# First group of two fused attention layers: four scores in a row, turns and copies at other units

**Profile.** How to read it: one execution, slowest core, us unless ns; L and a number is a source line. 1 busy time by engine, 2 the same in 40 slices (tenths; PEclk the granted TensorE clock), 3 DMA queues, 4 the chain that set the end, 5 groups by cost and what they waited for, 6 DMA issues and landing times.

```text
span 577.9 us, 10382 instructions
## 1 busy us (share of the span) xinstructions
PE 449.4 (78%) x3466; PEld 351.7 (61%) x3466; DVE 414.3 (72%) x1134; ACT 323.2 (56%) x741; POOL 144.2 (25%) x135
## 2 busy tenths in 40 slices
PE   1579979898589693766885886798688888999696
PEld 1356657566357573544654564565577777787686
DVE  7467857587857888758758847777478898884644
ACT  1567959689352224745954955785444726628320
POOL 5000100001520123122033032110262643533600
PEclk9879989899597997688987977899877999999889
DMA  7502111112000000010111110110000000000001
GB/s 201 180 20 55 39 37 39 32 46 50 6 14 2 1 19 19 19 37 18 39 34 22 33 23 9 27 38 20 0 2 0 1 2 19 1 2 18 2 0 37
DMA packets 24522, 16.80 MB, mean 29 GB/s; under 512 B 4128, under 2 KB 22176, under 8 KB 24352
## 3 DMA queue, kind: packets, MB, share of 16 engines
q1 hardware_dynamic: 24480, 16.26, 11.3%
HBM read 6.82 MB, written 1.05 MB: 14 GB/s over the span
## 4 chain that ended last, share of the span: by engine, by line
PE 45%; DVE 29%; ACT 14%; issue 9%; POOL 2%; ACTq 0%; DVEq 0%; POOLq 0%
PE bank L697 6%; PE bank L899 4%; PE bank L741 3%; PE bank L712 3%; PE bank L726 3%; PE bank L750 3%; PE bank L724 3%; DVE XH L1184 2%; PE bank L685 2%; ACT P L1011 2%; PE bank L684 2%; PE bank L843 2%; ACT KT L999 2%; PE bank L845 2%; DVE TH L1599 2%
## 5 line engine op out<-in xcount | busy, mean ns | idle before, releaser
L1303 DVE TENSOR_REDUCE negm<-bank 128x4 bf16<-128x512 f32 x128 | 87.3, 687 | 19.3 <-PE bank L712 17.5
L1011 ACT ACTIVATE P<-bank 128x512 f32<-128x512 f32 x128 | 77.2, 604 | 24.7 <-PE bank L726 23.6
L712 PE MATMUL bank<-KD,QT 128*128 128x512 f32 x128 | 69.2, 547 | 13.7 <-DVE negm L1303 8.3
L697 PE MATMUL bank<-ident,QK 128*128 128x128 f32 x256 | 42.7, 322 | 38.6 <-DVE QK L1195 23.3
L726 PE MATMUL bank<-QD,KT 128*128 128x512 f32 x128 | 65.0, 508 | 0.0
L697 PEld LDWEIGHTS bank<-ident,QK 128*128 128x128 f32 x256 | 34.9, 166 | 47.1 <-DVE QK L1195 27.0
L724 PE MATMUL bank<-MT,sel 128*128 128x128 bf16 x512 | 54.5, 232 | 0.0
L843 PE MATMUL bank<-wqkv_hi,QK 128*128 128x384 f32 x128 | 49.4, 386 | 2.9 <-DVE wide L1481 2.5
L557 POOL TENSOR_TENSOR rstd<-vpe,mhalf 128x4 f32<-128x4 f32 x16 | 16.2, 1012 | 139.1 <-DVE vpe L1178 139.1
L845 PE MATMUL bank<-wqkv_hi,QK 128*128 128x384 f32 x128 | 46.3, 362 | 0.0
L844 PE MATMUL bank<-wqkv_lo,QK 128*128 128x384 f32 x128 | 46.0, 360 | 0.0
(11 more groups left out here) (198 smaller groups left out, 1055.8 us busy)
## 6 DMA issues: line engine op xcount, KB each, us to landing
QD<-QT SPq DMA_DIRECT2D x128, 64.0 KB, 2.1
CT<-ctx_dram SPq DMA_DIRECT2D x8, 256.0 KB, 3.3
wide<-wqkv_dram SPq DMA_DIRECT2D x1, 1536.0 KB, 6.6
X<-x_dram SPq DMA_DIRECT2D x4, 256.0 KB, 5.4
out_dram<-X SPq DMA_DIRECT2D x4, 256.0 KB, 2.0
wmo<-wmo_dram SPq DMA_DIRECT2D x1, 512.0 KB, 6.9
wkv<-wkv_dram SPq DMA_DIRECT2D x2, 128.0 KB, 3.5
HT<-wg_dram SPq DMA_DIRECT2D x1, 192.0 KB, 5.6
```

The costliest lines, as they stand in the source:

```text
L697: i = nc.tensor.transpose(bank[SIDE[w]][:, t * S:(t + 1) * S], QK4[:, s, w, 4 * t:4 * t + 4].rearrange("p h a d -> p (h a d)"), ident[:])
L712: nc.tensor.matmul(bank[S_BANK[n % 2]][:], QT[:, s, t, :], KD[:, s % 2, t].rearrange("p j k -> p (j k)"), start=True, stop=True).then_inc( ...
L1011: nc.scalar.activation(P[:, n % PRING, :], bank[ST_BANK[n % 2]][:], ACT.Exp, scale=SCORE_SCALE)\
L1303: V_.tensor_reduce(negm[:, s, 4 * t:4 * t + 4], bank[S_BANK[n % 2]][:].rearrange("p (j k) -> p j k", j=4), AX, ALU.max, negate=True).then_ ...
```

**Old kernel.**

- median of 3 runs: 580.22 us (579.16 to 580.79)
- profiled execution: 579.68 us, span 577.9 us
- PE busy: 449.4 us (78%)
- PEld busy: 351.7 us (61%)
- DVE busy: 414.3 us (72%)
- ACT busy: 323.2 us (56%)
- POOL busy: 144.2 us (25%)
- chain that ended last: PE 45%, DVE 29%, ACT 14%, issue 9%, POOL 2%

**Task.**

```python
def reference(x, ctx, ...):
    x = x + xattn0(layernorm(x), ctx)      # softmax(q k^T / sqrt(8)) v, then Wo
    x = x + ffn0(layernorm(x))             # silu(x Wg) * (x Wu), then Wd
    x = x + xattn1(layernorm(x), ctx)      # q, k: layernorm over each head; rope(q)
    x = x + moe_attention1(layernorm(x))   # 16 experts' q, k, v mixed, causal attention
    return x
```

**Patch.** Three things change, all in the first group of each attention. `first_steps` issues scores 0 to 3 there and no longer scores 4 and 5, and the first turn of the maxima (`step_mt`) comes at unit 14 as before. In the group's own units 0 and 1, the second score matmul comes first and two scores follow it (4 and 5, then 6 and 7); from unit 2 on the order is the old one. The first group's turns, splits and copies take their units from a table of its own, FIRST: the turns of samples 1, 2 and 3 go from units 10, 14 and 17 (layer 1: 10, 13 and 16) to 13, 16 and 17.

```diff
@@ core
-                step_scores(of(n + AHEAD), of(n))
+                if isinstance(g, int) and g == 0 and n < AHEAD - TILES:
+                    step_scores(None, of(n))
+                    for unit in (2 * n + TILES, 2 * n + TILES + 1):
+                        step_scores(of(unit), None)
+                else:
+                    step_scores(of(n + AHEAD), of(n))
@@ tables
+        FIRST = (dict(WHEN[0], project=(2, 3, 4, 5), lo=(2, 3, 4, 5), turn=(6, 13, 16, 17), move1=(6, 13, 16, 17),
+                      move2=(6, 13, 16, 18), move3=(6, 13, 16, 18)),
+                 dict(WHEN[1], lo=(5, 8, 15, 15), turn=(6, 13, 16, 17), move_q=(6, 13, 16, 17), move1=(6, 13, 16, 17),
+                      move2=(6, 13, 16, 18), move3=(6, 13, 16, 18), hi=(5, 8, 15, 15)))
@@ side_steps
-                for name, when in WHEN[layer].items():
+                table = FIRST[layer] if isinstance(group, int) and group == 0 else WHEN[layer]
+                for name, when in table.items():
@@ first_steps
-                if ahead >= 0 and step_scores:
-                    if (n + 2) % TILES == 0 and n + 2 >= UNITS:
-                        step_mt(0, 0)
+                if step_scores and 0 <= ahead < TILES:
                     step_scores((0, ahead), None)
+                if step_scores and ahead == TILES:
+                    step_mt(0, 0)
```

**Forecast.** The prediction took a TensorE-ScalarE ping-pong over the two side banks as the bound, not scores or exponentials. Layer 0's 1.6 us plus layer 1's 1.5 made 3.1 us, giving 583.3 us, range 580.0 to 586.3.

**Effect.** The edit cost 0.87% of the run time.

The changed kernel takes 583.45 us (582.93 to 583.58) against 579.69 us (578.38 to 580.79) for the kernel before: ratio 1.0087, interval 1.0049 to 1.0125. It is slower, by 0.9%. (579.69 us is the median of four runs of the kernel before; the first three gave 580.22.) The profiled execution took 583.35 us with a span of 581.6 us, 3.7 us more than before.

What follows compares the result with a forecast made beforehand.

Steps and rivals of the forecast that it cites:

- What bounds the stage: First groups: a ping-pong between TensorE and ScalarE over two side banks; five copies of about 0.58 us before the next turn.
- Layer 0's term: Layer 0's first group: second turn 2.4 us later, about 0.8 us given back by exponentials, XT copy 1.6 us later.
- Layer 1's term: Layer 1's first group: second turn behind four scores, nothing given back, copy 1.5 to 2 us later, 1.5 summed.
- both delays last to the end: Behind both layers' XT copies the order of work is the old one, so the whole 3.1 us should remain.
- The strongest rival: Earlier first exponential carries through, 2.2 us in layer 0 and about 1.4 in layer 1: 576.6 us; faster 0.13.
- The remark that the clock is low at first and denser scores could raise it sooner: First group: transposes take 1.94 us at first, 1.07 later; denser scores could save under a microsecond per turn.

**Why the prediction was right, and where its sizes were off.**

**The main cause.** The changed kernel is slower, 583.45 against 579.69 us (ratio 1.0087), because it lengthens the chain of turn, five copies, next turn that the side banks force on TensorE and ScalarE in each attention's first group. The second turn starts behind four scores instead of one, and the third is pushed behind it. With the change in layer 0 alone, whose first turn ran at the same clock as before, the stretch from the first turn to the copy that opens the next group was 21.08 us against 19.47: 1.61 us. With only the second turn late and the third at its old unit (and the new order of the scores), the same stretch was 2.38 us longer than before, TensorE idled 3.13 us for the copies, and the kernel took 584.05 us (ratio 1.0114). In layer 1, where the copy came 2.43 us later, the new units also put the last two samples' splits between the second turn's copies and the third turn.

The starts of the second and third turn and of that copy, in us from the first turn in layer 0 and from ScalarE's first split in layer 1:

| kernel | layer 0: second, third, copy | layer 1: second, third, copy |
|---|---|---|
| before | 4.26, 9.33, 19.47 | 8.35, 14.19, 24.85 |
| changed | 7.26, 12.63, 22.25 | 10.14, 16.49, 27.28 |
| changed in layer 0 only | 6.09, 11.47, 21.08 | 8.36, 14.19, 24.85 |
| new order of the scores only | 4.26, 9.33, 18.59 | 8.36, 14.20, 26.24 |
| new scores, second turn late | 6.09, 11.13, 21.85 | 10.16, 15.20, 26.19 |
| changed, second turn back | 4.26, 10.87, 20.44 | 8.35, 15.00, 24.89 |
| changed, layer 1's splits back | 6.09, 11.47, 21.08 | 10.15, 15.19, 24.62 |

A turn took from 1.03 to 1.97 us, by TensorE's clock, and that shifts what stands behind it. The largest such differences are the changed kernel's first turn in layer 0 (1.94 against 1.07) and third in layer 1 (1.97 against 1.07), and the third in layer 0 with the new scores only (1.07 against 1.94).

**What bounds the stage** was named rightly: copies of 0.58 us each stand between two turns, and the fourth turn is released by the copy KT before and after. In layer 1 ScalarE makes a sixth copy, QT, for each turn.

**Layer 0's term** was 2.4 us lost at the second turn and 0.8 us given back by exponentials that fall into ScalarE's waits, net 1.6 us. The net came out at 1.61 us, in two traces, but its two parts did not come out, so the agreement is partly luck. The second turn started 1.83 us later (6.09 against 4.26). The forecast had counted each score with its whole 0.76 us, while two scores in a row start 0.6 us apart: the second turn before stood only 0.61 us behind the first score's start. From there to the copy 0.22 us came back and not 0.8. The third turn lost another 0.31 us, since it now stands behind the maxima's turn, the first second-score matmul and two scores, a second bound that the forecast did not count. Then 0.52 us came back up to the fourth turn, as no exponential stands any more between the third sample's copies. With the second turn alone back behind the first score the stretch was still 0.97 us over before: that is what the second bound costs by itself.

**Layer 1's term** was mis-sized: 1.5 us forecast, 2.43 us measured. The sum took the low end of its own 1.5 to 2 us, though it placed the second turn 2.1 us later with nothing given back. Measured, the second turn started 1.79 us later and the third 2.30. The prediction saw that both last splits come ahead of the first exponential but not that they come into the chain itself. With the second turn late, ScalarE reaches them only after the second's copies, and the third turn then waits for the splits. With the splits alone back at their old units the third turn started 1.30 us sooner, and the kernel took 580.90 us (ratio 1.0030); with the second turn alone back it started 1.49 us sooner, and the kernel took 580.83 us (1.0031). In both the rest of the third turn's delay, 1.0 and 0.8 us, was gone by the copy (24.62 and 24.89 against 24.85 us), on a way where ScalarE no longer waited 0.75 us for the eighth score. So the loss at layer 1's copy takes both together. Part of the 2.43 us is clock: the changed kernel's third turn took 0.90 us longer than that of before. Without it 1.5 us are left, which is the size forecast, but whether the schedule brings the lower clock was not tried.

**That both delays last to the end** held in the run with layer 0 alone: 1.80 us at the copy, 1.93 at layer 1's first split, 1.5 between the spans. In the trace of the changed kernel it held in sum only. Of layer 0's 2.78 us, 1.17 was no part of the schedule, 0.87 of it the first turn's clock. On the way to layer 1 the difference fell to 224.59 - 223.14 = 1.45 us, and most of that fall came at the end of layer 0's attention. There TensorE resumed its work 2.78 us later than before (157.17 against 154.39), both times at the clock's low level behind a stretch of over 4 us without a matmul, and the granted clock then rose at nearly the same time in both traces (us of the span, length, busy us and instructions of PE, PEld, DVE, ACT and POOL, granted clock as a share of full speed, DMA share, GB/s; kernel before, then after):

```profile
157.00:160.00 3.00, 3.00 (x26) 2.18 (x22) 0.69 (x1) 1.03 (x3) 0.00 (x0) 0.50 0.31 66
160.00:163.00 3.00, 2.91 (x37) 1.97 (x36) 2.45 (x13) 2.15 (x4) 0.00 (x0) 0.99 0.13 27
```

```profile
157.00:160.00 3.00, 2.83 (x18) 2.10 (x22) 2.65 (x11) 0.29 (x1) 0.00 (x0) 0.50 0.00 0
160.00:163.00 3.00, 3.00 (x44) 2.01 (x38) 1.47 (x3) 1.42 (x4) 0.00 (x0) 0.88 0.32 69
```

The later kernel does less of its work at the low level: VectorE's token statistics that follow start at 161.25 before and 163.03 after, 1.78 us apart where it had been 2.88 at the third XT copy (108.12 and 111.00). That is one pair of executions; with layer 0 alone changed the granted clock in 160 to 163 us was 0.67, and the delay stayed. The sum, 1.45 + 2.43 = 3.9 us, less 0.2 by the end, is the 3.7 us between the spans; the forecast was 3.1. That the forecast time of 583.3 us came so near 583.45 is partly luck too: it was counted from 580.22 us, the median of three runs, and the kernel before took 579.69 us here, so a start 0.5 us too high made up for a loss sized 0.7 us too low.

**Do the whole times agree?** The two kernels in which layer 0's loss alone is left, the change in layer 0 only and the changed kernel with layer 1's splits back, took 581.10 and 580.90 us beside 579.74 and 579.29 us for the kernel before: 1.4 and 1.6 us. That fits the 1.61 us of the traces, though the first of them can't be told from no change (ratio 1.0019, 0.9972 to 1.0067).

**The strongest rival**, that an earlier first exponential would carry through to 576.6 us, is refuted: the exponential came 1.64 us earlier in layer 0 and the copy behind the stage 2.77 us later; from the common start of layer 1 it came 2.0 us earlier (16.16 against 18.18 us) and the copy 2.43 us later.

**The remark that the clock is low at first and denser scores could raise it sooner** did not come true in the changed kernel: in layer 0 the third turn took 1.91 us, and in layer 1 the third and fourth took 1.97 and 1.94 us where before they took 1.07 and 1.94. Nor was the clock low at first: the first turn of the kernel before took 1.07 us, and the second and third 1.94. With the new order of the scores alone layer 0's third turn did take 1.07 us; one execution does not show whether the order brought that.

**What stays open.** How much of layer 1's 2.43 us is clock that the schedule itself brings was not separated. The new order of the scores with all turns at their old units took 580.68 us (ratio 1.0039, 1.0001 to 1.0077) though its profiled span equals that of before. Its layer 1 stretch was 1.39 us longer because ScalarE waited 2.13 instead of 0.75 us for the eighth score, and its layer 0 stretch 0.88 us shorter, by the clock of one turn. Each kernel has one trace, so the stretches rest on one execution each; only layer 0's 21.08 us was seen in two.

**What to carry to other kernels.**

Find the chain that a shared bank or buffer forces (fill, copy out, refill), and count the start of each of its links, not the first result behind it: here the first exponential came 1.6 us earlier and the stage ended later. When a link is moved behind other work, look at every step that shares its engines' queues, as layer 1's splits became a link of their own once they stood behind the late second turn's copies. Matmuls in a row start closer together than each one lasts, so count what a row of them costs by the spacing of their starts. An effect of one to three microseconds in 580 is better read as a stretch from a common start in two traces than from whole times, with a look at whether the same instructions ran at the same clock in both.

**What the runs showed of the hardware.**

The same eight transposes, layer 0's first turn, which stands ahead of everything that the change touches, took 1.07 us in seven of the eight traces and 1.94 us in that of the changed kernel, at the two levels of TensorE's clock (2.4 and 1.2 GHz). In 21 to 23 us of the span the granted clock was 1.00 in the kernel before and 0.50 in the changed one, and in both TensorE had been busy for 0.21 of the 2 us ahead of that. So two traces of the same code can differ by 0.87 us at one turn, about half of what this change costs in layer 0. The Trainium skill, "TensorE: Matmul & The Clock Gate", Part 1, says that the number of slow matmuls at a kernel's start differs from run to run of one kernel; these traces show the like at 21 us of the span, with the 0.87 us.

A copy of 32 partitions x 512 took ScalarE 0.58 us and one of 128 x 512 took 0.59 us, so four of a turn's five copies move a quarter of the data each at the price of a whole one.
